# The order of half tiles in the chunk loop of a linear attention layer fused with a three-layer MLP

### What does this kernel compute?

```python
qkv = x @ Wqkv + bqkv
q, k, v = split(qkv, 3)
# per head; two quadrature nodes s, 32 features each
xn   = x_head / max(norm(x_head), 1e-12)
arg  = clip(einsum('bhtd,rhdm->rbhtm', xn, omega) * sqrt(2*s) - s, -20, 20)
feat = exp(arg) / sqrt(32) * sqrt(max(weight, 0))
# chunks of 128 tokens, causal linear attention with a carried state
kv_cur = cumsum(k_f * v) + kv_state
k_cur  = cumsum(k_f) + k_state
ctx = q_f . kv_cur ;  den = max(q_f . k_cur, 1e-6) ;  out = ctx / den
x = layernorm(x + (out @ Wout + bout))
# MLP with weights of +1 and -1, k0 512x1024, k1 1024x1024, k2 1024x256
h = concat([x, -x])
h = relu(s0 * h @ W0) * 2
h = relu(s1 * h @ W1) * 2
h = s2 * h @ W2
x = layernorm(x + h)
```

### What was edited?

On TensorE, the first half of tile 6 of layer two, which stood after the first scores, stands ahead of them. In a chunk, both halves of the causal sums come one after the other, then both halves of the next chunk's scores, then the addition to the state. On VectorE, the sums are taken out of PSUM ahead of the masks, both masks follow, and the division comes after them.

```diff
@@ VectorE, sequence @@
                         if c < TT - 1:
+                            take_sums(c, a, steps)
                             mask(c + 1, 0, a)
-                            take_sums(c, a, steps)
+                            mask(c + 1, 1, a)
                             divide(c, a, steps)
-                            mask(c + 1, 1, a)
                             if c:
                                 residual(c - 1, a, steps)
@@ TensorE, sequence @@
                 if following is not None:
                     turn_in(following)
+                if f is not None:
+                    hidden1(6, f, halves[0])
                 if a is not None:
                     for half in range(2):
                         scores(0, half, a)
                 if following is not None:
                     pe.wait_ge(xt_taken, following * KT + KT)
-                if f is not None:
-                    hidden1(6, f, halves[0])
+
                 for c in range(TT):
                     if a is not None:
                         if c < TT - 1:
                             turn_kf(c, a)
                         causal_sum(c, 0, a)
+                        causal_sum(c, 1, a)
                         if c < TT - 1:
                             scores(c + 1, 0, a)
-                        causal_sum(c, 1, a)
-                        if c < TT - 1:
+                            scores(c + 1, 1, a)
                             add_state(c, a)
-                            scores(c + 1, 1, a)
                         if c:
                             project_out(c - 1, a)
```

### What does the profiler show before the change?

One profiled execution on the slowest core, in us unless ns is written; L12 is line 12 of the kernel. 1 busy time (PEld: TensorE's weight loads), 2 busy tenths in 40 slices (PEclk: granted clock), 3 DMA queues, 4 the chain that ended last, 5 costly groups with the idle time before them and its releaser, 6 DMA issues.

```text
span 1415.7 us, 35685 instructions
## 1 busy us (share of the span) xinstructions
PE 1366.8 (97%) x14208; PEld 890.0 (63%) x14208; DVE 982.1 (69%) x2201; ACT 601.9 (43%) x1042; POOL 287.3 (20%) x540
## 2 busy tenths in 40 slices
PE   4899999999999999999999999999999999999987
PEld 2756757566575766757567575765757567575654
DVE  5776776767667676676777767676676777767663
ACT  1856262452615436162352615436263362615421
POOL 5030040501305031040501305031050401305010
PEclk8799999999999999999999999999999999999999
DMA  4000010000100001010010001000010010100000
GB/s 119 17 1 16 3 31 2 12 21 2 31 2 31 2 2 31 2 31 2 1 31 2 31 2 31 2 2 31 2 31 2 1 31 2 31 2 16 2 16 15
DMA packets 23481, 22.77 MB, mean 16 GB/s; under 512 B 4648, under 2 KB 22952, under 8 KB 23336
## 3 DMA queue, kind: packets, MB, share of 16 engines
q1 hardware_dynamic: 23072, 20.45, 4.8%
q10 hardware_dynamic: 264, 0.00, 0.0%
HBM read 12.06 MB, written 8.39 MB: 14 GB/s over the span
## 4 chain that ended last, share of the span: by engine, by line
PE 90%; ACT 5%; issue 2%; DVE 2%; DMA 0%; ACTq 0%; SPq 0%; DVEq 0%
PE fring L959 30%; PE ring L917 12%; PE fring L971 8%; PE ring L1007 8%; PE ring L988 5%; PE o_ps L1036 5%; PE ring L1064 4%; PE fring L943 4%; PE s_ps L1054 4%; PE ring L1017 3%; PE o_ps L1041 3%; PE o_ps L943 2%; PE s_ps L943 2%; ACT feat L509 2%; ACT feat L522 1%
## 5 line engine op out<-in xcount | busy, mean ns | idle before, releaser
L959 PE MATMUL fring<-h,w 128*128 128x512 f16 x2048 | 465.1, 379 | 4.1 <-ACT xT L455 4.1
L959 PEld LDWEIGHTS fring<-h,w 128*128 128x128 f16 x2048 | 193.0, 98 | 233.5 <-issue 6.7
L692 DVE TENSOR_TENSOR probs<-ring,causal 128x512 f32<-128x512 f32 x256 | 161.6, 676 | 122.1 <-PE ring L1007 122.0
L376 POOL TENSOR_TENSOR rn_t<-rn 128x64 f32<-128x64 f32 x96 | 28.9, 301 | 991.7 <-DVE ssq L681 986.7
L644 DVE SCALAR_TENSOR_TENSOR h<-fring,h 128x512 f16<-128x512 f32 x192 | 131.2, 690 | 128.7 <-ACT h L436 127.9
L436 ACT ACTIVATE h<-fring 128x512 f16<-128x512 f32 x192 | 113.9, 593 | 207.8 <-PE fring L959 186.9
L917 PE MATMUL ring<-wqkv_sb,xT 128*128 128x512 f32 (+1 forms) x512 | 175.1, 493 | 2.1 <-issue 1.0
L1007 PE MATMUL ring<-feat 64*128 64x128 f32 x2048 | 149.7, 286 | 4.7 <-ACT feat L522 3.4
L820 DVE TENSOR_SCALAR feat<-ring,cst 128x512 f32<-128x512 f32 x128 | 97.8, 805 | 66.4 <-PE ring L988 66.4
L917 PEld LDWEIGHTS ring<-wqkv_sb,xT 128*128 128x128 f32 x512 | 94.9, 192 | 73.7 <-issue 67.6
L1007 PEld LDWEIGHTS ring<-feat 64*128 64x128 f32 x2048 | 125.2, 188 | 22.4 <-issue 19.1
(11 more groups left out here) (125 smaller groups left out, 1773.7 us busy)
## 6 DMA issues: line engine op xcount, KB each, us to landing
x_land<-in_x SPq DMA_DIRECT2D x16, 512.0 KB, 5.4
out<-y SPq DMA_DIRECT2D x16, 512.0 KB, 3.5
h<-in_k SPq DMA_DIRECT2D x1, 1024.0 KB, 7.0
wqkv_sb<-in_Wqkv SPq DMA_DIRECT2D x1, 768.0 KB, 6.2
h<-in_k SPq DMA_DIRECT2D x1, 512.0 KB, 8.5
bqkv_sb<-in_bqkv SPq DMA_DIRECT2D x1, 384.0 KB, 6.7
om<-in_omega SPq DMA_DIRECT2D x16, 16.0 KB, 2.3
wout_sb<-in_Wout SPq DMA_DIRECT2D x1, 256.0 KB, 2.5
```

Source lines behind the costliest of these rows:

```text
L692: tt(probs[:, 2 * half + odd, :, :], ring[n % RING][:, :].rearrange("p (h t) -> p h t", h=4), causal[:, :].unsqueeze(1).to_broadcast([P, 4 ...
L959: ins = mm(fring[n % F_RING][:, :], w1[:, k, m * P:(m + 1) * P], h0[:, k, part, :], start=(k + part == 0), stop=(k == HT - 1 and part == 1))
```

### What were the times without the change?

| | before |
|---|---|
| runs | 1415.9, 1418.31, 1418.34 us |
| median | 1418.31 us |
| profiled execution | 1417.66 us, span 1415.7 us |
| TensorE matmul busy | 1366.8 us (97%), 14208 instructions |
| VectorE busy | 982.1 us (69%) |
| ScalarE busy | 601.9 us (43%) |
| GpSimd busy | 287.3 us (20%) |
| granted TensorE clock, mean | 0.987 |

### What was expected?

TensorE, busy for 97% of the span, was taken to bound the kernel where the change acts. 1418.3 less 8 for waits, less 12 for tile shapes, plus 1 for later masks gave near 1399 us, range 1390 to 1410.

### Did it help?

The edit saved 1.3% of the run time.

| | before | after |
|---|---|---|
| median | 1417.17 us (4 runs, 1415.9 to 1418.34) | 1399.24 us (4 runs, 1396.19 to 1399.9) |
| ratio to before | | 0.9868 (95% interval 0.9856 to 0.988) |
| profiled execution, span | 1415.7 us | 1394.2 us |
| TensorE matmul busy | 1366.8 us | 1353.5 us |
| granted TensorE clock, mean | 0.987 | 0.985 |

The kernel became 17.9 us faster, 1.3%. The same 14208 matmul instructions keep TensorE busy for 13.3 us less. (Neighbouring matmuls overlap in this profile, so a busy time also holds part of what lies between groups.)

What follows compares the result with a forecast made beforehand.

Steps and rivals of the forecast that it cites:

- the two waits of TensorE ahead of the chunk loop: Before the chunk loop: waits for ScalarE's exponentials and the copies into xT both go, 0.53 us in 15 sequences, 8 us.
- fewer changes of tile shape: In the chunk loop: sums and scores are each left once less in three chunks, 0.2 to 0.3 us a chunk, 10 to 16 us.
- VectorE's later first masks: First chunk: masks begin later and end near the second half of the sums, costing 0 to 0.2 us a sequence, up to 3.
- the first round: Round without an MLP: the prediction gave it no term of its own and counted the shape gain over 48 chunks.
- The way to the other side: Each sequence waits 1.5 us or more on masks, leaving a shape costs nothing: about 1425 us; chance of slower 0.03.

### Why was the prediction nearly right as a sum, and which of its steps missed?

The prediction was 1399 us, with 1390 to 1410 as its range, and the kernel took 1399.24. The direction and the two causes hold. Two gains were forecast too small, one loss was too small as well, and one loss was missing. In the terms of the sum: the two waits of TensorE ahead of the chunk loop were to give 8 us and gave 13.2, fewer changes of tile shape 12 and gave 15.2 in the rounds with an MLP, VectorE's later first masks were to cost 1 and cost 6.6, and the first round, which had no term, cost 3.5. That makes 18.3 us in place of 19, so the number is near because the misses cancel, which is luck.

**The main cause.** TensorE does the same matmuls and loses less time between them. A round becomes 1.45 us shorter in the part that was reordered: 0.88 us ahead of the first chunk, 0.34 in the second chunk and 0.34 in the third, less 0.11 lost in the first. Fifteen rounds with an MLP give 21.8 us, and the first round gives 3.5 us back: 18.3. The medians differ by 17.9 us, but this is not a close balance, as the rows come from profiled executions whose spans differ by 21.5 us: 1.4 of that is the start, which the change does not touch, and 1.8 lie outside the part that was reordered. With the half tile's move alone the kernel took 1409.7 us, with the chunk order alone 1404.64, each against 1416.56.

**The two waits.** The prediction said that putting the half tile of layer two ahead of the first scores lets both TensorE's wait for ScalarE's exponentials and its wait for the copies into xT go, 0.53 us a round. They went, and with the move alone too, and the stretch shrank by 0.88 us in place of 0.53, 13.2 us in 15 rounds in place of 8. The step took the listed idle times for what the waits cost, and that was too small. By the starts of rows the two halves of the first scores and both gaps held the engine for 2.85 us before the change (722.73 to 725.58); the same two halves without a gap take 1.98.

**Leaving a shape of tile.** The prediction took 0.11 us for leaving the shape of the sums and guessed 0.1 to 0.2 for the scores, 0.2 to 0.3 a chunk (over 48 chunks its terms give 10 to 15 us, not the 10 to 16 that it states). Two halves of the sums standing together save 0.13 us (1.89 in place of 2 x 1.01), two halves of the scores 0.20 (1.98 in place of 2 x 1.09), 0.34 with the rounding of a chunk (7.20 to 6.86). The term was a little too small. That it is the change of shape, and not what waits for what, was shown by putting only the addition to the state between the halves of the scores: no wait is listed there, and each of the chunks took 0.20 us longer, 7.06 us for the second. Nor is it the end of just any group: a half tile of layer two (128x128) holds the engine for 1.73 us where a group of its own shape follows and for 1.82 where the 64x128 scores follow. The Trainium skill, "TensorEngine Tiling (Array Packing)", section "Tiling Modes", Key Properties, says: "Changing tiling mode (not just tile) drains the TensorE". The trace agrees: the last piece of the sums held the engine for 0.33 us before the change, the others for 0.22.

**The masks of the first chunk.** The prediction gave back 0 to 0.2 us a round, up to 3 us, because the masks begin later. It looked only at the second half of the sums, and it kept the old length of the first half, although that half no longer ends in a change of shape. It also overlooked that the second half of the transposed keys needs a bank that a mask has to empty. The loss measured 0.17 us inside the transposes and 0.27 inside the sums, 0.44 a round, 6.6 us in 15. With the first masks cut to a quarter of their width, the first chunk fell from 5.46 to 5.08 us, 0.38 of the 0.44, and the kernel to 1392.96 us.

**The first round.** The sum took all rounds as alike, and this step failed. In the round without an MLP ScalarE turns the weights into f16 between the chunks. The new order asks for the bank of the copied keys at the second half of the scores, ahead of the addition to the state, and TensorE gets there sooner; it waited 2.16 us, where it waited 1.47 us before the change, and about 0.5 us more inside the group for the second of two copies. The granted clock fell to 0.50 from about 65.6 to 72.5 us, which cost about 3.1 us by the rows. Less what the shapes gain, the round took 79.2 us in place of 75.7. With two of the weight tiles moved from the first chunk to later ones the wait was no longer listed, the clock stayed at 1.00 and the round took 75.0 us.

**The way to the other side.** The prediction named a wait of 1.5 us a round or more because VectorE reads the sums ahead of the masks. It did not come: the first masks cost 0.44 us a round, and leaving a shape does cost. (Its 1425 us do not follow from its own terms either: 1418.3 less 8 for the waits that go, plus 15 times 1.5, is about 1433.) With VectorE's old order put back and TensorE's new one kept, the kernel took 1395.94 us and the chunks took what they take in the changed kernel. VectorE's order neither made the gain nor cost anything in the rounds with an MLP.

**What stays open.** Three of four runs of the changed kernel took 2.5 to 3.7 us longer than the profiled one. Their mean clocks are 0.983 to 0.985 against 0.985, which fits a longer stretch at the low level in some of them, but one of them has 0.985 and 1398.71 us, and they have no trace. With VectorE's old order the median was 3.3 us lower, though the intervals overlap; how much of it is the first round (2.2 us by its rows) and how much is spread stays open too. The half tile's move alone and the chunk order alone each gained about 2 us less in the medians than their rows add up to, and that is not explained.

### What carries over to other kernels?

On an engine that is busy 97% of the time, look at the distance from start to start and not at the busy time: what a group holds beyond count times rate is the price of leaving it, and groups of one shape that can stand together save that price each time. When such a step is shortened, every engine that hid behind it has less time, so go through its buffers once more, with the new lengths, and do so for the first round by itself, where other work stands on the same engines.

### What did the runs show of the hardware?

- One change of shape less saved 0.13 us at the 128x32 tiles of the sums and 0.20 us at the 64x128 tiles of the scores, both in fp32 and at the full clock. A 128x128 half tile in f16 held the engine for 0.09 us more ahead of another shape (1.82 us) than ahead of its own (1.73).
- A short wait inside a group is not in the list of waits. The changed kernel lost 0.44 us a round to masks, and the list between 400 and 1200 us has no line for it; only the longer rows show it (1.21 in place of 1.04 us for the transposes), because the modelled end of the matmul before covers the gap.
- One wait of TensorE cost more than its own length. In the changed kernel, in that with the chunk order alone and in that with the short masks TensorE stood for 2.16, 2.17 and 2.17 us in the first round, started again, and about 1 to 2 us later the granted clock fell to 0.50, for 6.8, 3.4 and 6.8 us; that cost about 3.1 us in the changed kernel. In the kernels whose wait at that place was 1.47 us (before), 1.48 us (half tile alone), 1.61 us (state between the scores), or 0.72 and 1.24 us apart (VectorE's old order), it stayed at 1.00.
